# Decay bias of a causal attention kernel carried wholly by the correction matmul, with one exponential for both heads of a pair

### What does this kernel compute?

```python
def _L0_attn_ref(x, w_qkv, w_o, log_xi):          # x: (8, 2048, 1024), 16 heads of 64
    qkv = (x @ w_qkv).reshape(b, n, 3, H, dh)
    q, k = rotary(q), rotary(k)                    # for half of the heads
    d_mat = jnp.abs(pos[:, None] - pos[None, :])
    xi = jnp.exp(log_xi)
    decay = -e * d_mat[None, :, :] / xi[:, None, None]      # e = 1 for odd heads, else 0
    causal = jnp.where(pos[:, None] >= pos[None, :], 0.0, -jnp.inf)
    scores = jnp.einsum('bhqd,bhkd->bhqk', q, k) * dh ** (-0.5) + (decay + causal)
    attn = jax.nn.softmax(scores, axis=-1)
    out = jnp.einsum('bhqk,bhkd->bhqd', attn, v)
    return out.reshape(b, n, H * dh) @ w_o

def _L0_ffn_ref(x, weight, gate_w, lora_U, lora_V):
    gate = jax.nn.softmax(xt @ gate_w.T, axis=-1)
    t = jnp.einsum('nh,erh->ner', xt, lora_U)
    return xt @ weight.T + scaling * jnp.einsum('ne,eor,ner->no', gate, lora_V, t)

xn = _layernorm(x)
y = x + _L0_attn_ref(xn, ...) * _silu(_L0_ffn_ref(xn, ...))
```

### What does the change do?

The moving operand of the correction matmul now has nine rows for each head in place of one: three of ones, three of the multiples of 16 and three of the remainders of the query position relative to the key tile (a ramp of 2432 columns, of which each step takes a window). onex holds in the same nine rows 8/xi times the key's place or -8/xi, each split into three bf16 terms. So the whole distance is added in PSUM, the bias is the same constant for both heads, and all pairs take one exponential. The matmul that spread 1/xi is gone; the logarithms come from DRAM already in the partitions in which they are used; VectorE builds onex by 4 multiplications and 5 operations of 512 columns, ahead of its first eviction. ScalarE takes a logarithm of a constant right after the first memsets, so that its table load is done there, ahead of three of its DMA issues.

```diff
--- before.py
+++ after.py
@@ -25,6 +25,7 @@
 NC = 4
 CW = 512
 NP = 4
+RAMP = 2432
 
 SWAP = [(j + 16) % 32 for j in range(32)]
 PAIRS = ((0, 4), (1, 5), (2, 6), (3, 7), (8, 12), (9, 13), (10, 14), (11, 15))
@@ -41,10 +42,19 @@
 def build_consts():
     c = {}
     pos = np.arange(N, dtype=np.float64)
-    iota = 128.0 * (np.arange(16)[None, :] - 12) + np.arange(128)[:, None] - (CW - 1)
-    c["c_iota"] = iota.astype(np.float32)
-    row = 8.0 * (CW - 1 - np.arange(CW, dtype=np.float64)).reshape(1, CW)
-    c["c_row"] = row.astype(ml_dtypes.bfloat16)
+    part = np.zeros((128, 130), dtype=np.float32)
+    for k in range(2):
+        part[64 * k:64 * k + 3, 0:128] = np.arange(128)
+        part[64 * k + 3:64 * k + 9, 0:128] = -1.0
+        for r in range(9):
+            part[64 * k + r, 128] = -1.0 if r % 3 >= 1 else 0.0
+            part[64 * k + r, 129] = -1.0 if r % 3 == 2 else 0.0
+    c["c_part"] = part
+    x = np.arange(RAMP) - 384
+    ramp = np.ones((9, RAMP))
+    ramp[3:6] = 16 * (x // 16)
+    ramp[6:9] = x % 16
+    c["c_ramp"] = ramp.astype(ml_dtypes.bfloat16)
     inv_freq = 10000.0 ** (-(np.arange(0, DH, 2, dtype=np.float64) / DH))
     theta = pos[None, :] * inv_freq[:, None]
     cosv, sinv = np.cos(theta), np.sin(theta)
@@ -91,7 +101,9 @@
          np.asarray(lora_U, dtype=np.float32).reshape(ER, D).T], axis=1))
     d["w_vlT"] = np.ascontiguousarray(
         np.asarray(lora_V, dtype=np.float32).transpose(0, 2, 1).reshape(ER, D))
-    d["logxi"] = np.ascontiguousarray(np.asarray(log_xi, dtype=np.float32).reshape(1, HEADS))
+    lx = np.asarray(log_xi, dtype=np.float32)
+    d["logxi"] = np.ascontiguousarray(np.repeat(
+        np.stack([lx[[PAIRS[p][k] for p in range(1, NPAIR, 2)]] for k in range(2)]), 64, axis=0))
     return d
 
 
@@ -222,9 +234,9 @@
     w_ffT = nc.dram_tensor("w_ffT", [128, 8 * D], F32, kind="ExternalInput").ap()
     w_gu = nc.dram_tensor("w_gu", [128, 8 * GU], F32, kind="ExternalInput").ap()
     w_vlT = nc.dram_tensor("w_vlT", [ER, D], F32, kind="ExternalInput").ap()
-    logxi_h = nc.dram_tensor("logxi", [1, HEADS], F32, kind="ExternalInput").ap()
-    c_iota = nc.dram_tensor("c_iota", [128, 16], F32, kind="ExternalInput").ap()
-    c_row = nc.dram_tensor("c_row", [1, CW], BF16, kind="ExternalInput").ap()
+    logxi_h = nc.dram_tensor("logxi", [128, 4], F32, kind="ExternalInput").ap()
+    c_part = nc.dram_tensor("c_part", [128, 130], F32, kind="ExternalInput").ap()
+    c_ramp = nc.dram_tensor("c_ramp", [9, RAMP], BF16, kind="ExternalInput").ap()
     c_trig = nc.dram_tensor("c_trig", [128, NC * 2 * CW], BF16, kind="ExternalInput").ap()
 
     x_t = x_hbm.rearrange("(n p) d -> n p d", p=128)
@@ -259,8 +271,7 @@
     wgu = sbuf("wgu", [128, DT * GU], BF16)
     wvl = sbuf("wvl", [128, D], BF16)
     onex = sbuf("onex", [128, 4 * 128], BF16)
-    posrow = sbuf("posrow", [128, CW], BF16)
-    biast = sbuf("biast", [128, 8 * 16], F32)
+    ramp = sbuf("ramp", [128, RAMP], BF16)
     trig = sbuf("trig", [128, 2 * CW], BF16)
     rot = sbuf("rot", [128, 4 * CW], BF16)
     oc = sbuf("oc", [128, 1024], F32)
@@ -278,10 +289,8 @@
     psO = psum("psO", [128, 1024], F32)
     psF = psum("psF", [128, 1024], F32)
 
-    ones1 = oc[0:1, 0:128]
-    iota = oc[:, 128:144]
-    invxi = oc[0:1, 144:160]
-    invxib = oc[:, 160:176]
+    part = oc[:, 0:130]
+    invxi = oc[:, 132:136]
     wff = wqk[:, 0:8192]
     wo = wqk[:, 8192:16384]
     wv_f32 = wv[:, 0:8192].bitcast(F32)
@@ -322,6 +331,8 @@
         return VA[:, lo:lo + 64]
 
     d_const = sem("d_const")
+    d_logxi = sem("d_logxi")
+    d_rows = sem("d_rows")
     d_trig = sem("d_trig")
     d_x = [sem(f"d_x{k}") for k in range(4)]
     d_wqk = [sem(f"d_wqk{k}") for k in range(8)]
@@ -339,7 +350,6 @@
     d_st = [sem(f"d_st{k}") for k in range(2)]
     v_const = sem("v_const")
     a_invxi = sem("a_invxi")
-    pe_bc = sem("pe_bc")
     v_tab = sem("v_tab")
     v_stat = sem("v_stat")
     v_mv = sem("v_mv")
@@ -383,9 +393,6 @@
                 tr = tensor.transpose(ps_tr(i)[:, 128 * dt2:128 * dt2 + 128],
                                       xn_stage(i)[:, 128 * dt2:128 * dt2 + 128], ident[:])
             tr.then_inc(pe_xt, 1)
-        tensor.wait_ge(v_const, 1)
-        tensor.wait_ge(a_invxi, 1)
-        tensor.matmul(psO[:, 512:528], ones1[:], invxi[:], start=True, stop=True).then_inc(pe_bc, 1)
 
         def halves(out, weights, moving, start, stop):
 
@@ -471,7 +478,7 @@
             decay = pair_is_decay(p)
             if t == 0:
                 if c == 0 and p == 0:
-                    tensor.wait_ge(v_tab, 2)
+                    tensor.wait_ge(v_tab, 6)
                 if pair_is_rope(p):
                     tensor.wait_ge(v_add, rope_index(c, p, 1) + 1)
                 else:
@@ -485,11 +492,12 @@
                 mm = tensor.matmul(psS[:, lo + pre:lo + 512], KT[rows, kt:kt + 128],
                                    QO[rows, q + pre:q + 512], start=True, stop=not decay)
             if decay:
+                x = 384 + 128 * (4 * c - t)
                 for k in range(2):
                     lo, rows = 1024 * (s % 2) + 512 * k, slice(64 * k, 64 * k + 64)
                     mm = tensor.matmul(psS[:, lo + pre:lo + 512],
                                        onex[rows, 128 * (p // 2):128 * (p // 2) + 128],
-                                       posrow[rows, pre:512], start=False, stop=True)
+                                       ramp[rows, x + pre:x + 512], start=False, stop=True)
             mm.then_inc(pe_sc, 1)
 
         def attend(s):
@@ -528,11 +536,12 @@
             pass
 
     def scalar_program(scalar):
-        scalar.dma_start(invxi[:], logxi_h).then_inc(d_const, 16)
-        scalar.dma_start(iota[:], c_iota).then_inc(d_const, 16)
+        scalar.dma_start(invxi[:], logxi_h).then_inc(d_logxi, 16)
         scalar.wait_ge(v_const, 1)
+        scalar.activation(gst[:, 3:4], onec[:], AF.Ln, bias=zeroc[:, 0:1], scale=1.0)
+        scalar.dma_start(part[:], c_part).then_inc(d_rows, 16)
         for k in range(2):
-            scalar.dma_start(posrow[64 * k:64 * k + 1, :], c_row).then_inc(d_const, 16)
+            scalar.dma_start(ramp[64 * k:64 * k + 9, :], c_ramp).then_inc(d_const, 16)
         scalar.dma_start(trig[:], c_trig[:, 0:2 * CW]).then_inc(d_trig, 16)
         def copy_transposed(i):
             dst = xnT[:, 0:4096].rearrange("p (d n) -> p d n", n=512)[:, :, 128 * i:128 * i + 128]
@@ -550,12 +559,13 @@
 
         for i in range(4):
             inverse_deviation(i)
+            if i == 0:
+                scalar.wait_ge(d_logxi, 16)
+                scalar.activation(invxi[:], invxi[:], AF.Exp, bias=zeroc[:, 0:1],
+                                  scale=-1.0).then_inc(a_invxi, 1)
             if i >= 1:
                 copy_transposed(i - 1)
         copy_transposed(3)
-        scalar.wait_ge(d_const, 64)
-        scalar.activation(invxi[:], invxi[:], AF.Exp, bias=zeroc[0:1, 0:1],
-                          scale=-1.0).then_inc(a_invxi, 1)
         def gate_exp(j):
             e = gu[:, (j % 2) * GU:(j % 2) * GU + NE]
             scalar.wait_ge(v_gsub, j + 1)
@@ -607,16 +617,8 @@
                 scalar.wait_ge(pe_av, s - NP + 1)
             src = psS[:, 1024 * (s % 2):1024 * (s % 2) + 1024].rearrange("p (k q) -> p k q", k=2)
             dst = P[:, 1024 * (s % NP):1024 * (s % NP) + 1024].rearrange("p (k q) -> p k q", k=2)
-            if pair_is_decay(p):
-                m = t - 4 * c + 12
-                for k in range(2):
-                    b = 16 * (p - 1 + k) + m
-                    ac = scalar.activation(dst[:, k, pre:512], src[:, k, pre:512], AF.Exp,
-                                           bias=biast[:, b:b + 1], scale=0.125)
-                ac.then_inc(a_exp, 1)
-            else:
-                scalar.activation(dst[:, :, pre:512], src[:, :, pre:512], AF.Exp,
-                                  bias=biasc[:, 0:1], scale=0.125).then_inc(a_exp, 1)
+            scalar.activation(dst[:, :, pre:512], src[:, :, pre:512], AF.Exp,
+                              bias=biasc[:, 0:1], scale=0.125).then_inc(a_exp, 1)
             if t == 1 and s > 1:
                 log_den(NPAIR * c + p - 1)
             if t == 2 and s > 2:
@@ -638,27 +640,29 @@
         vector.memset(zeroc[:], 0.0)
         vector.memset(biasc[:], -M0)
         vector.memset(onec[:], 1.0)
-        vector.memset(onex[:], 0.0)
-        vector.memset(posrow[:], 0.0)
         vector.memset(ones64[:], 1.0)
         vector.memset(ident[:], 1.0)
-        vector.memset(ones1[:], 1.0).then_inc(v_const, 1)
+        vector.memset(ramp[:], 0.0).then_inc(v_const, 1)
 
         def tables():
-            vector.wait_ge(v_const, 1)
-            vector.wait_ge(pe_bc, 1)
-            vector.tensor_copy(invxib[:], psO[:, 512:528]).then_inc(v_tab, 1)
-            vector.wait_ge(v_tab, 1)
-            for p in range(1, NPAIR, 2):
-                for k in range(2):
-                    h = PAIRS[p][k]
```

(28 more changed lines are left out.)

### What does the profiler show before the change?

One profiled execution on the slowest core, in us unless ns is written; L12 is line 12 of the kernel. 1 busy time (PEld: TensorE's weight loads), 2 busy tenths in 40 slices (PEclk: granted clock), 3 DMA queues, 4 the chain that ended last, 5 costly groups with the idle time before them and its releaser, 6 DMA issues.

```text
span 657.0 us, 14956 instructions; the slowest of 8 cores (654.5 to 657.0 us)
## 1 busy us (share of the span) xinstructions
PE 592.6 (90%) x5154; PEld 245.9 (37%) x5154; DVE 330.8 (50%) x658; ACT 441.6 (67%) x694; POOL 71.2 (11%) x153
## 2 busy tenths in 40 slices
PE   1888988899999999999999999999999999999873
PEld 0444433343333333333333333434433443444331
DVE  5458778764665433253362224444554545354454
ACT  2223333335677668878878888897988878887760
POOL 3101100101001100001010000101000010100004
PEclk9999989999999999999999999999999999999997
DMA  7999613230000000006015011212222252110003
GB/s 192 158 212 208 114 25 61 60 83 16 18 17 18 17 1 1 1 2 113 18 31 102 1 33 38 84 51 83 68 67 67 67 196 75 60 42 13 3 1 129
DMA packets 27262, 41.88 MB, mean 64 GB/s; under 512 B 16692, under 2 KB 16694, under 8 KB 26678
## 3 DMA queue, kind: packets, MB, share of 16 engines
q1 hardware_dynamic: 24880, 29.63, 16.2%
q0 software_dynamic: 2016, 11.03, 10.4%
q10 hardware_dynamic: 294, 0.27, 0.1%
HBM read 39.89 MB, written 8.39 MB: 73 GB/s over the span
## 4 chain that ended last, share of the span: by engine, by line
PE 69%; DVE 14%; issue 8%; ACT 5%; DMA 2%; DVEq 1%; ACTq 0%; SPq 0%
PE psF L392 38%; PE psO L509 15%; PE psS L485 12%; PE psS L490 4%; DVE rot L707 2%; DVE rot L712 2%; DVE oc L792 2%; DVE oc L791 1%; ACT P L618 1%; DMA QO<-x 1%; ACT P L614 1%; ACT oc L598 1%; DMA tgT<-tg 1%; PE psF L393 1%; DVE QO L801 1%
## 5 line engine op out<-in xcount | busy, mean ns | idle before, releaser
L614 ACT ACTIVATE P<-psS,biast 128x512 bf16<-128x512 f32 (+3 forms) x320 | 179.4, 623 | 29.1 <-PE psS L490 26.5
L618 ACT ACTIVATE P<-psS,biasc 128x1024 bf16<-128x1024 f32 (+3 forms) x160 | 154.4, 982 | 38.9 <-PE psS L485 38.2
L392 PE MATMUL psF<-xnT,wqk 128*64 128x512 bf16 x512 | 140.1, 396 | 5.2 <-DVE KT L708 3.3
L393 PE MATMUL psF<-xnT,wqk 128*64 128x512 bf16 x512 | 140.3, 397 | 0.0
L485 PE MATMUL psS<-QO,KT 64*128 64x512 bf16 (+3 forms) x640 | 114.5, 354 | 10.0 <-ACT P L618 5.4
L509 PE MATMUL psO<-P,VA 128*64 128x512 bf16 (+3 forms) x640 | 112.9, 348 | 10.1 <-DVE oc L791 10.1
L509 PE MATMUL psO<-P,ones 128*64 128x512 bf16 (+3 forms) x640 | 112.9, 348 | 2.3 <-DVE oc L792 1.9
L876 POOL TENSOR_SCALAR_AFFINE_SELECT P<-P 128x256 bf16<-128x256 bf16 x128 | 54.4, 425 | 546.6 <-ACT P L614 286.0
L485 PEld LDWEIGHTS psS<-QO,KT 64*128 64x128 bf16 x640 | 31.7, 92 | 119.5 <-issue 116.6
L392 PEld LDWEIGHTS psF<-xnT,wqk 128*64 128x64 bf16 x512 | 48.0, 112 | 69.7 <-issue 44.2
L392 PE MATMUL psF<-wqk,xnT 128*64 128x512 bf16 x256 | 70.4, 384 | 3.7 <-DVE wv L736 2.3
(11 more groups left out here) (95 smaller groups left out, 696.6 us busy)
## 6 DMA issues: line engine op xcount, KB each, us to landing
wv<-x SPq DMA_DIRECT2D x12, 512.0 KB, 3.8
y<-wv SPq DMA_DIRECT2D x24, 256.0 KB, 2.1
QO<-x SPq DMA_DIRECT2D x8, 512.0 KB, 7.2
KT<-x SPq DMA_DIRECT2D x8, 512.0 KB, 7.7
wqk<-w_qk POOLq DMA_DIRECT2D x8, 512.0 KB, 22.3
wv<-w_v POOLq DMA_DIRECT2D x2, 1024.0 KB, 24.9
wqk<-w_ffT POOLq DMA_DIRECT2D x1, 2048.0 KB, 16.2
wqk<-w_o POOLq DMA_DIRECT2D x1, 2048.0 KB, 16.0
```

Of the source, the lines that this page charges most:

```text
L392: tensor.matmul(out[0:64, :], weights[:, 0:64], moving, start=start, stop=stop)
L393: return tensor.matmul(out[64:128, :], weights[:, 64:128], moving, start=start, stop=stop)
L614: ac = scalar.activation(dst[:, k, pre:512], src[:, k, pre:512], AF.Exp, bias=biast[:, b:b + 1], scale=0.125)
L618: scalar.activation(dst[:, :, pre:512], src[:, :, pre:512], AF.Exp, bias=biasc[:, 0:1], scale=0.125).then_inc(a_exp, 1)
```

### How fast was the old version?

| what | value |
|---|---|
| median of the runs | 658.49 us (657.95 to 713.46) |
| profiled execution, its own time | 658.52 us |
| span of its slowest core | 657.0 us (cores 654.5 to 657.0) |
| busy PE, ACT, DVE, POOL | 592.6, 441.6, 330.8, 71.2 us |
| mean granted clock | 0.985 to 0.989 |
| 200 to 330 us: PE, ACT busy | 125.37, 101.61 of 130.00 us |
| 450 to 570 us: PE, ACT busy | 116.67, 101.19 of 120.00 us |
| 640 to 657 us: PE, DVE busy | 5.97, 8.56 of 17.00 us |
| the chain that ended last: PE, DVE, issue, ACT | 69%, 14%, 8%, 5% |

### Did it help?

About level: a run takes 0.23% less time than it did.

The changed kernel takes 657.11 us (median of 20 runs) against 658.64 us for 20 runs of the kernel before; the ratio is 0.9977, 95% interval 0.9969 to 0.9984. It is faster, by 1.5 us, a third of the 4.3 us forecast and inside the stated range of 649.5 to 658.0. Both profiled executions have core 5 as the slowest. The cores are less alike than before: 651.3 to 656.5 us, where they were within 654.5 to 657.0. In some executions the cores of one die run at a lower clock and the time is 668 us or more; the ratios and the figures over repeated runs are without them.

The account below looks back on a forecast made before the run. TensorE was taken to bound the decay-pair steps, with ScalarE's work mostly hidden. The terms summed as 658.5 - 3 - 0.8 - 0.4 = 654.3 us, range 649.5 to 658.0.

Parts of the forecast that it names:

- the term of the exponential: Decay-pair steps: one exponential for two takes about 20 us off ScalarE, of which 3 us shortens the kernel.
- the removed matmul and exponential of 1/xi: At the start: the exponential of 1/xi and a matmul of 0.58 us leave the first projection's path, 0.8 us.
- VectorE's table work: At the start: VectorE's table work no longer delays the second eviction, a gain of 0.4 us.
- the table load: At the start: moving the 1.28 us load gives nothing, as VectorE turns to the second x tile before normalising the first.
- TensorE's listed waits for score exponentials: Score steps: 5.4 + 3.3 = 8.7 us in 16 waits bound the exponential's gain; a third was counted, 3 us.
- some waits would shrink by more: Waits from a backlog ScalarE built over several steps can shrink by more than 0.15 us.
- The start's own terms: Before the first scores: 0.8 us from the first projection's path and 0.4 us from the second eviction.
- The risk named on the other side: First eviction waits for ramp rows; landing near 30 us, they slip the start by 5 us, giving 662 us.

### Why the kernel gained 1.5 us and not 4.3

**The direction was right; the term of the exponential was mis-sized, and the sum had no term for what a shorter ScalarE program moves.** The prediction summed 3 us from merging the two exponentials of a decay pair, 0.8 us from the removed matmul and exponential of 1/xi, 0.4 us from VectorE's table work, and nothing from the table load: 4.2 us, or 4.3 against the median of 658.64. Three runs give the terms as they were: 1.9 us for the start and what else is left of the change (the changed kernel with two exponentials put back, ratio 0.9971, 0.9963 to 0.9980), 1.3 us for the exponential (merged alone in the kernel before), and 1.8 us lost by an instruction fetch that collides with a transfer (the fetch moved away again, ratio 0.9950 in place of 0.9977). That is 1.4 us against 1.5 measured. The first two were forecast at 1.2 and 3, the third not at all. So the collision is the main cause of the shortfall, with 1.8 us, and the exponential comes next to it with 1.7; the start made up for 0.7.

**The exponential, forecast 3 us: 1.3 us by itself.** With only the exponentials merged in the kernel before (and a part of the distance left out), the ratio was 0.9981 (0.9971 to 0.9990), 1.3 us. The changed kernel says the same where nothing collides: with two exponentials its ratio is 0.9971, with one and the fetch moved 0.9950, 1.4 us apart. ScalarE did save its 20 us (busy 441.6 to 419.0), but TensorE waits for it in few places. The prediction took all of TensorE's listed waits for score exponentials, 8.7 us in 16 waits, as the bound and counted a third of them. But 5.4 us of these stand behind the exponential line of the pairs without decay, which the change does not touch, and they stayed. Behind the exponentials that the change merges there were 3.3 us in four waits, and merging took 0.67 us off these: where a wait was long it fell by 0.15 us, what one merged pair saves. The prediction expected that some waits would shrink by more, where ScalarE had fallen behind over several steps; one did, from 0.36 to 0.17. As much again came off four steps that end in no listed wait. Of the 223 steps from the third chunk on, eight became shorter, by 0.1 to 0.4 us, all in decay pairs.

**What the sum did not have: an instruction fetch and the clock behind it.** ScalarE's program lost 159 instructions, so that its fetches come at other points of the work. One of them, a packet of 8 KB of queue 14, now falls into the transfer that transposes the gate product near 596 us; the transfer lands 3.0 us after its issue in place of 2.2, and TensorE waits 1.79 us there on the slowest core in place of 0.96. Every core loses 0.67 us in that step, and three of eight profiled cores go to half clock right after it, for a further 1.7 us. Sixteen waits that are already met, put into ScalarE's idle time at the start, move its fetches; of the 223 steps only this one changed by more than 0.04 us, back by 0.64, and the ratio to the kernel before went from 0.9977 (0.9969 to 0.9984) to 0.9950 (0.9938 to 0.9963), 1.8 us of 658.6. Without the collision the change is worth 3.3 us. Taking one instruction off ScalarE's program, the early logarithm, had the same effect on the step and gave 0.9960 (0.9945 to 0.9975). Over the repeated runs 34% of the changed kernel's core spans have a mean clock under 0.986 (44 of 128), 9% of the kernel's before, 10% of those with the fetch moved (4 of 40) and 18% of those with two exponentials.

The slowest core of the profiled execution had a second half-clock stretch, at 626 us, and its lead of 2.4 us at step 288 became 0.5 us at the end. That stretch is not the collision's alone: it begins up to 1.5 us after the end of a TensorE wait of about 2 us for an exponential, and it comes on 16 of the 56 profiled cores without the collision and on 6 of 8 with it. Each costs 1.7 us, and on eight cores it is in part luck whether the slowest has it. Whether the collision makes it more frequent stays open.

That queue 14 is the instruction fetch of an engine is how the profile names it ("instruction"). The Trainium skill, page "DMA: Bandwidth & Descriptors", section "Queues, rings and completion order", puts the refill in row 14 as well, on rings of the same 16 engines as the data; the trace agrees on the row. The Trainium skill, page "Runtime: NRT & Kernel Launch", section "Instruction fetch mechanics", calls the cost of crossing a block "mostly hidden"; for ScalarE itself no stall shows here, but the measured 0.8 us on another queue's transfer is not hidden, and the measurement decides. It also gives blocks of 256 instructions; in these traces ScalarE's fetches come 128 instructions apart in packets of 8,192 bytes, near its instructions 1084, 1212 and 1340 (at 500.94, 549.10 and 595.82 us on core 2 of the changed kernel), and here too the measurement decides.

**The slowest core counts, and the cores came apart.** The middle core of the repeated runs went from 656.0 to 653.0 us, twice the gain of the metric. One part is the clock above. The other is the start: VectorE took up the second x tile at 9.1 to 9.8 us before and at 7.4 to 10.7 after, early on most cores and late on two. A first explanation put the early start on the trig load, which the changed kernel issues later; with that alone in the kernel before there was no change (1.0001). A second put it on the early table load; that alone in the kernel before gave 1.0005, and the changed kernel without it starts just as early (first projection 18.4 to 21.6 us). What remains is the exchange of the small loads of constants, which was not tried by itself, so the cause stays open.

**The start's own terms, forecast 1.2 us: 1.9 us.** From the pick-up of the second x tile to the first projection it was 12.03 us and is 11.43: 0.6 us from the removed exponential and matmul, forecast 0.8. From the first projection to the first scores it was 17.2 us and is 15.3 to 16.9, 1.0 us in the median, forecast 0.4 for VectorE's table work. Here the changed kernel follows TensorE's speed and the kernel before did not. The projections start 0.43 us apart at first and 0.21 us apart later, as at half and at full clock. In the changed kernel the pace doubles 2.8 to 6.0 us after the first projection, and the stretch takes 15.3 us on the core with 2.8 and 16.9 on the one with 6.0; before, it took 17.2 on seven of eight cores, with 3.4 as with 5.8. The earlier pick-up of x on most cores is in neither term. So the profiled start gained 2.6 us on the median core and 1.1 us on the slowest. That the start gave more than forecast was not reasoned in the prediction: it is luck, and it made up for a part of the other two misses.

**The table load, forecast to be worth nothing: right.** The kernel before with nothing but the early load ran at 1.0005 (0.9996 to 1.0014); VectorE takes up the next x tile before it needs the first deviation. The load took 1.28 us in either place. The Trainium skill, page "ScalarE: Activation LUTs", section "What ACT_TABLE_LOAD costs", gives about 1283 ns for it and says that it copies from a slot on the engine; the trace agrees on the duration, with 1283 ns as the mean of the load.

**The risk named on the other side did not come.** The ramp rows landed in time: VectorE's nine operations ran from 19.2 to 23.9 us on the slowest core, ahead of the first eviction at 25.6.

### What carries over to other kernels?

Where one engine bounds the kernel, price work taken off another by the waits that stand behind the very line that changes, each of them shortened by about what one operation saves; waits behind a sister line that stays are no part of the bound. Here that gives 0.6 us for four waits, and 1.3 us were measured, since steps whose waits are too short for the list moved too: it is a lower estimate. When a change shortens an instruction stream by much, compare the two traces step by step: a step that grew on every core by the same amount is a candidate for a collision (here with a fetch), and a few met waits, which move the fetches and no work, test it. With the slowest of eight cores as the metric, look at the spread and at each core's clock before believing that a mechanism gave little.

### What did the runs show of the hardware?

- A single instruction packet of 8 KB in the time of a transpose of 160 packets moved its landing from 2.2 to 3.0 us after the issue; a fetch that started 0.4 us later in relation to it (2.1 us after the issue in place of 1.7) left it alone.
- ScalarE's fetches come 128 of its instructions apart, and a wait that is already met counts as one, so adding 16 waits or removing one logarithm at the start of the program changed how a transfer over 570 us later went.
- A TensorE wait 0.7 to 0.9 us longer (1.63 to 1.85 us in place of 0.96) was followed by a half-clock stretch on three of eight cores, which cost 1.7 us each; with the wait at its old length no core of the other seven profiled kernels had one there.
- One exponential of 128x1024 takes 1109 ns and two of 128x512 started 0.63 us apart take 1.26 us; the saving of 0.15 us a step was as expected, only its worth was not.
